# One pool of eight PSUM banks, a first product in two halves and a new schedule, in a three-stage transformer kernel on eight cores

## The chip, the cores and the metric

The kernel runs on the eight cores of one Trainium2 chip. The 64 images of the batch are shared out, eight to a core; every core runs the same program on its own images and its own copy of the weights, and the cores exchange nothing. A core has TensorE (PE: matmuls, whose results land in PSUM; PEld is its loading of weights), VectorE (DVE), ScalarE (ACT), GpSimd (POOL), SyncE (SP, which here issues all transfers) and 16 DMA engines. PSUM has eight banks of 2 KiB per partition. The metric is device microseconds of the slowest core, median of several executions; lower is better.

## The reference, cut to what matters

Per image there are 196 patches of 768 numbers. Two class rows make 198 rows of 192 channels, which the kernel holds as two tiles of T = 99 rows.

```
tokens = patches @ W_map.T + b_map ; class row ahead ; + positions     # embed
x      = layernorm over the whole image, times ln_w, plus ln_b
q,k,v  = x by head @ Wq, Wk, Wv + biases                               # 12 heads of 16
h      = tokens + softmax(q k^T / 4) v                                 # soft
h      = second class row ahead of h                                   # 198 rows
y      = layernorm(h) per row, rounded to a fixed-point grid
q,k,v  = y @ wqkv + bqkv, rounded; s = round(q k^T); z = round(s v)    # qkv, fixed: no softmax
h      = h + round(z @ wp + bp)
y      = layernorm(h) per row                                          # route
p      = softmax(y @ router_w.T + router_b); the two best of 8 experts
h      = h + (weighted sum of the two experts' y @ expert_w.T + expert_b)   # experts
```

## The kernel before, in words

**Work and tiles.** The stages of one image are `load`, `embed`, `soft`, `qkv`, `fixed`; `route` and `experts` run on units of 256 rows (eight images have 1584 rows: seven units, the last with one tile of 128). Each product that must be exact in float32 is built from parts of numbers: patches and `W_map` are split into a high and a low part (`XT_high`, `XT_low`, `W_map_high`, `W_map_low`), and a token product is three passes over six chunks of the contraction, 18 matmuls per tile of 99 rows, 36 per image (`embed.ptok0` and `embed.ptok1`). The parts come from two pieces of work per half of the chunks: a copy with rounding (`load.high0`, `load.high1`, on ACT or DVE) and a subtraction (`load.low0`, `load.low1`, on POOL or DVE); the same for the map (`setup.high_map`, `setup.low_map`).

**Steps and plan.** `step_table` lists every step with its engine (or two engines that could do it), two durations in ns, the steps that it comes after, and for PE steps the kind of PSUM tile that it fills and the step that empties it. `Plan` runs through the table once at build time. At each turn it looks for the steps that could start first and takes, on that engine, the one with the lowest rank: a rank is the image's number times `STAGGER`, less the length of the chain behind the step, plus one number per stage (`BACK`) and one per step (`EXTRA`). So these numbers, together with the durations, set the order of instructions on each engine, which engine does a step that has two, and which bank a product goes to. When the kernel runs nothing of this is decided again: every engine goes through its list in order, and waits are on semaphores that count finished steps.

**Tilings.** PE steps have three tilings of the array: `rows` (`soft.pqk`, `soft.pmx`, `soft.psc`, `fixed.psc`: two matmuls side by side on 64 rows each, lines L1116, L1171, L1194, L1205), `columns` (`soft.pz`, `fixed.pz`: four side by side on 32 columns each, L1216) and `whole`. The plan adds `SWITCH` = 95 ns to a step whose tiling differs from the one before, and lowers the rank of a step that stays in the tiling by `STAY`.

**PSUM.** Four tiles G of one bank and two tiles S of two banks (`BANKS = {"G": 4, "S": 2}`). S takes the `rows` steps and `soft.pzt`, whose results are wide; G takes the rest. A product waits until its tile's last content has been read (`vacant`, by the counters of ACT and DVE). The plan holds a product back until the steps that its reader also needs are done; the expert products 2, 3, 6 and 7 of the last three units (`LATE_IN_PAIRS`) are an exception, and go to S tiles.

**Fillers.** Where the plan sees PE idle ahead of a step, `kept_streaming` puts matmuls of ones into the step's own empty bank (L1279, two records in the trace for each); 40 such stand at the very start.

**Transfers.** All are issued by SP in one list. At the start: half 0 of the map, half 0 of image 0's patches, half 1 of the map, half 1 of the patches, then five small tensors (`addends`), the weights of stage `soft`, image 1, and the rest.

**Names for the steps below.** L1054 to L1056 are the three passes of a token product. L660 and L663 are helpers that copy and subtract for any step. `embed.tok` (L1462) adds positions to the tokens; `embed.psum` (L1100) and `embed.negmean` (L1468) make the image's mean; `setup.place` (L1772 to L1779) and `setup.pwa` (L1149) put the weights of `soft` in their places. `soft.mx` (L1512) reads the scores of `soft.pmx` (L1171); `soft.hi` and `fixed.s` are copies by ACT at L1305, `soft.p` the exponentials at L1344, `soft.nma` and `soft.nmb` the copies into `stA`. `experts.acc` (L1703) adds two experts' results to `acc`, two instructions per step; `fixed.o32` (L1586) and `fixed.H2` (L1598) close the third stage of an image. The expert weights are split into parts by seven steps, `setup.high0_e` to `setup.bias1_e`.

## Time and profile before

| | us |
|---|---|
| median of 3 runs (lowest, highest) | 329.63 (328.17, 338.62) |
| profiled execution, its own time | 326.39 |
| its span on the slowest core, core 2 | 324.6 |
| spans of the eight cores | 316.6 to 324.6 |
| PE busy on core 2 | 303.3 (93%) |
| DVE busy | 261.4 (81%) |
| ACT busy | 195.7 (60%) |
| POOL busy | 76.7 (24%) |
| DMA, mean of 16 engines | about 29% of the span |

Spans run from a core's first instruction to its last; the time of an execution is that of the slowest core with some 2 us around it. A matmul's record starts when it enters the array and ends when its result is out, so records of a stream overlap: a stream's pace is read from start to start, and "busy" counts an array that waits for its own pipeline as busy. TensorE's granted clock is 1.00 at 2.4 GHz and 0.50 at 1.2 GHz; values between are means over a stretch.

### The profile page before, as it was taken

Reading aid. Unit: us, or ns where it says so; the run is one execution under the profiler, and the core shown is the slowest. Engines: PE = TensorE matmul, PEld = TensorE weight load, DVE = VectorE, ACT = ScalarE, POOL = GpSimd, SP = SyncE. Lnnn points to the kernel's source line nnn. Section 1 sums busy time; section 2 is a strip of 40 time slices with the busy share of each in tenths; the row PEclk is TensorE's granted clock in tenths of the full one; section 3 lists DMA queues with packets and bytes.
Section 4 is the critical chain, followed back from the end, with each engine's and each line's share of the span. In section 5 each row is a group of like instructions: output and inputs, shape, how many; then the busy total and the mean of one; then the engine's idle time right before and its main releaser. Section 6 shows DMA issues by size and latency. Waiting matters only on the chain.

```text
span 324.6 us, 8553 instructions; the slowest of 8 cores (316.6 to 324.6 us)
## 1 busy us (share of the span) xinstructions
PE 303.3 (93%) x3016; PEld 247.4 (76%) x3016; DVE 261.4 (81%) x665; ACT 195.7 (60%) x381; POOL 76.7 (24%) x126
## 2 busy tenths in 40 slices
PE   8898996999999989999899799999899899999995
PEld 8896864778878867787588587677677678789895
DVE  3449899459888896788899999888977669788897
ACT  2159678628588778788954875668786372640200
POOL 7532540004432050220401431112401003001210
PEclk9999859559999999999999999999999999999999
DMA  7938320000546223220330004303442244101000
GB/s 176 288 102 260 82 78 0 2 0 8 108 64 126 45 36 39 50 48 22 47 80 9 3 2 58 67 12 37 83 58 54 50 56 94 45 3 39 6 27 29
DMA packets 29028, 19.41 MB, mean 60 GB/s; under 512 B 21787, under 2 KB 25975, under 8 KB 28987
## 3 DMA queue, kind: packets, MB, share of 16 engines
q1 hardware_dynamic: 28987, 18.87, 28.2%
q8 instruction: 25, 0.41, 0.6%
q14 instruction: 16, 0.13, 0.1%
HBM read 13.99 MB, written 3.65 MB: 54 GB/s over the span
## 4 chain that ended last, share of the span: by engine, by line
PE 53%; DVE 17%; issue 12%; ACT 7%; DMA 6%; SPq 3%; POOL 1%; DVEq 0%; ACTq 0%; POOLq 0%
PE G L1216 9%; PE S L1116 4%; PE G L1042 3%; DVE acc L1703 3%; PE G L1246 3%; PE S L1205 3%; PE S L1194 3%; PE S L1237 3%; PE G L1279 3%; DVE nm L1512 3%; PE S L1171 2%; DMA XT<-x_dram 2%; PE G L1054 2%; DVE stA L1499 2%; PE G L1092 2%
## 5 line engine op out<-in xcount | busy, mean ns | idle before, releaser
L1512 DVE TENSOR_REDUCE nm<-S 99x4 f32<-99x788 f32 x48 | 45.9, 972 | 4.4 <-PE S L1171 4.2
L1305 ACT ACTIVATE S<-S 99x792 int16<-99x792 f32 x48 | 39.3, 831 | 12.6 <-PE S L1205 12.3
L1344 ACT ACTIVATE PA<-S 99x792 f32<-99x792 f32 x48 | 38.7, 830 | 6.8 <-PE S L1194 5.9
L1499 DVE SCALAR_TENSOR_TENSOR stA<-hiA,Wa,S 128x396 fp32r<-128x396 f32 x48 | 29.3, 621 | 6.1 <-ACT hiA L1305 5.5
L1703 DVE SCALAR_TENSOR_TENSOR acc<-G,gate,acc 128x192 f32<-128x192 f32 x71 | 29.0, 415 | 4.1 <-PE G L1096 2.4
L1279 PE MATMUL G<-ones 99*99 99x99 f32 x242 | 30.2, 281 | 1.1 <-POOL ones L1789 1.1
L660 DVE CAST SB<-S 99x792 f32<-99x792 int16 x41 | 24.4, 599 | 7.5 <-ACT S L1305 3.4
L1279 PEld LDWEIGHTS G<-ones 99*99 99x99 f32 x242 | 27.2, 192 | 3.3 <-POOL ones L1789 1.1
L1054 PE MATMUL G<-W_map_high,XT_high 128*99 128x192 f32 x96 | 26.3, 274 | 1.4 <-DVE XT_low L663 1.4
L1216 PE MATMUL G<-PA,xp 99*32 99x198 f32 x384 | 24.5, 372 | 0.9 <-DVE negmean L1468 0.6
L1055 PE MATMUL G<-W_map_low,XT_high 128*99 128x192 f32 x96 | 25.1, 261 | 0.0
L1305 ACT ACTIVATE hiA<-S 128x792 fp32r<-128x792 f32 x24 | 19.5, 830 | 9.2 <-PE S L1116 9.0
L1056 PE MATMUL G<-W_map_high,XT_low 128*99 128x192 f32 x96 | 25.0, 260 | 0.0
L1116 PE MATMUL S<-xTA,Wa 64*128 64x198 f32 x192 | 23.1, 368 | 0.5 <-DVE nm L1512 0.5
L660 ACT ACTIVATE stA<-G 2x396 fp32r<-2x396 f32 x36 | 17.7, 493 | 8.9 <-PE G L1042 7.7
L1171 PE MATMUL S<-stA 64*99 64x198 f32 x192 | 20.2, 294 | 3.0 <-DVE stA L1499 1.6
L1194 PE MATMUL S<-stA 64*99 64x198 f32 x192 | 19.4, 297 | 3.0 <-ACT stA L660 1.4
L1216 PE MATMUL G<-SB,vB 99*32 99x198 f32 x384 | 21.6, 337 | 0.3 <-DVE SB L660 0.3
L1205 PE MATMUL S<-stB 64*99 64x198 bf16 x192 | 17.9, 263 | 3.1 <-DMA stB<-heads_scratch 1.2
L1171 PEld LDWEIGHTS S<-stA 64*99 64x99 f32 x192 | 13.0, 169 | 9.8 <-issue 4.4
L1116 PEld LDWEIGHTS S<-xTA,Wa 64*128 64x128 f32 x192 | 17.1, 202 | 4.1 <-issue 3.7
L1194 PEld LDWEIGHTS S<-stA 64*99 64x99 f32 x192 | 12.7, 171 | 9.3 <-issue 4.0
(210 smaller groups left out, 767.5 us busy)
## 6 DMA issues: line engine op xcount, KB each, us to landing
stB<-heads_scratch SPq DMA_DIRECT2D x128, 37.1 KB, 2.1
XT<-x_dram SPq DMA_DIRECT2D x16, 294.0 KB, 3.6
heads_scratch<-parts SPq DMA_DIRECT2D x16, 148.5 KB, 6.0
SB<-w_e_dram SPq DMA_DIRECT2D x1, 1536.0 KB
out_dram<-acc SPq DMA_DIRECT2D x6, 192.0 KB, 2.0
PA<-wmap_dram SPq DMA_DIRECT2D x2, 288.0 KB, 4.6
PA<-w_b_dram SPq DMA_DIRECT2D x1, 576.0 KB
rows<-H SPq DMA_DIRECT2D x4, 74.2 KB
```

The lines of the kernel that those rows point to most:

```text
L660: return nc.scalar.activation(dst, src, ACT.Copy) if self.key == "ACT" else nc.vector.tensor_copy(dst, src)
L1054: mm(dst, x_high[:, c, rows], w_high[:, c, columns], start=(c == 0), stop=False)
L1116: last = mm(b[:, pair, s * ROWS:(s + 1) * ROWS], Wqk[rows, g, s, :], xTA[rows, g, :], start=True, stop=True)
L1171: last = mm(s[0:T, h, t * ROWS:(t + 1) * ROWS], stA[rows, g, 0, pair, tile_rows(t)], stA[rows, g, 1, pair, :], start=True, stop=True)
L1194: last = mm(s[0:T, h, t * ROWS:(t + 1) * ROWS], stA[rows, g, 1, pair, tile_rows(t)], stA[rows, g, 0, pair, :], start=True, stop=True)
L1216: last = mm(b[32 * j:32 * j + 32, 0:n], v[:, t, 4 * g + j, :], weights[0:T, pair, j % 2, t, :], start=(t == 0), stop=(t == 1))
L1279: mm(spare, ones[:], ones[:], start=True, stop=True)
L1305: return nc.scalar.activation(dst, src, ACT.Copy, scale=scale)
L1344: nc.scalar.activation(PA[0:T, (PAIRS * i + p) % D_PARTS].rearrange("p h c r -> p h (c r)"), bank(f"soft.psc{p}", i)[0:T, :, 0:2 * ROWS], ...
L1499: v.scalar_tensor_tensor(stA[:, g, s], hiA[:, (GROUPS * i + g) % D_HIGH, :, columns], low_rows[:, s:s + 1], bank(f"soft.pqk{g}", i)[:, :, ...
L1512: v.tensor_reduce(nm[:, (GROUPS * i + g) % 2, pair], scores[:, :, :, 1:], AX.X, ALU.max, negate=True)\
L1703: v.scalar_tensor_tensor(acc[:, d, t, :], bank(f"experts.pe{u}", i)[:, o + e * W:o + (e + 1) * W], gate[:, i % D_XTC, t, 2 * q + e:2 * q + ...
```

## The change

It makes three changes to the program, and gives the planner new numbers.

- The eight banks become four tiles of two banks (`P0` to `P3`). A step of kind S takes a whole tile, a step of kind G either half. The plan chooses the bank that is free first, and of equals the one whose neighbour becomes free last. A step of kind S may have to wait for two earlier readers. The exception for the late expert products goes.
- The first image's token product is split by the contraction: `embed.ptok0` makes chunks 0 to 2 for both tiles (18 matmuls) and waits for the low parts of half 0 alone; `embed.ptok1` makes chunks 3 to 5. Its result takes both banks of a tile. The other images stay as they were, 18 matmuls per tile, and wait for both halves.
- `STAY`, `LEAN`, `STAGGER`, `BACK`, `EXTRA` and some durations in the table are new, and so the order on every engine, the choice of engine and the fillers.

The transfers at the start are the same and in the same order, as are the kinds and numbers of PE steps (397) and what they compute. The 40 matmuls of ones at the very start stay, too.

```diff
@@ step_table
-    add("embed.ptok0", "PE", (1770, 1858), "load.low0 load.low1 setup.low_map0 setup.low_map1", "G", "embed.tok")
-    add("embed.ptok1", "PE", (1770, 1858), "embed.ptok0")
+    add("embed.ptok0", "PE", (1770, 1858), "load.low0 setup.low_map0 load.low1@1", "G", "embed.tok")
+    add("embed.ptok1", "PE", (1770, 1858), "load.low1 setup.low_map1 embed.ptok0")
@@ Plan
-BANKS = {"G": 4, "S": 2}
-LATE_IN_PAIRS, LATE_UNITS = [f"experts.pe{u}" for u in (2, 3, 6, 7)], 3
+BANKS = 8
-    SWITCH, STAY, LEAN = 95.0, 2160.17, {"DVE": 44.13}
-    STAGGER, WINDOW = 29671.43, 100.0
+    SWITCH, STAY, LEAN = 95.0, 21140.26, {"DVE": 137.49}
+    STAGGER, WINDOW = 31447.91, 100.0
...
-        held = {k: list(others(k, emptied_by)) for k, (_, _, emptied_by, _) in steps.items() if emptied_by and not self.late(*k)}
+        held = {k: list(others(k, emptied_by)) for k, (_, _, emptied_by, _) in steps.items() if emptied_by}
...
-                    times = []
-                    for b, holder in enumerate(holders[fills]):
-                        if holder is None:
-                            times.append((0.0, b))
-                        elif steps[holder][2] in end:
-                            times.append((end[steps[holder][2]], b))
-                    if not times:
+                    emptied = [0.0 if h is None else end.get(steps[h][2], math.inf) for h in holders]
+                    if fills == "S":
+                        at, slot = min((max(emptied[b:b + 2]), b) for b in range(0, banks, 2))
+                    else:
+                        _, _, slot = min((max(at + self.WAKE[e], start), -emptied[b ^ 1], b) for b, at in enumerate(emptied))
+                        at = emptied[slot]
+                    if at == math.inf:
                         continue
@@ tower
-        tiles = {"G": [ps(f"G{i}", [128, 512]) for i in range(BANKS["G"])],
-                 "S": [ps(f"S{i}", [128, 2, 512]) for i in range(BANKS["S"])]}
+        tiles = [ps(f"P{i}", [128, 2, 512]) for i in range(BANKS // 2)]
...
-                if plan.filled_before[step, i]:
-                    filler, image = plan.filled_before[step, i]
+                for filler, image in sorted(plan.filled_before[step, i]):
                     pe.wait_ge(*done(emptied_by[filler], image))
...
+            def tokens(i, k):
+
+                pe.wait_ge(*done(f"load.low{k}", i))
+                g = bank("embed.ptok0", i) if k else vacant("embed.ptok0", i)
+                if i == 0:
+                    for t in (0, 1):
+                        last = three_passes(g[0:T, t, 0:W], tile_rows(t), range(3 * k, 3 * k + 3))
+                else:
+                    pe.wait_ge(*done("load.low1", i))
+                    last = three_passes(g[0:T, k * W:(k + 1) * W], tile_rows(k), range(KC))
+                last.then_inc(pe_done["embed"], 1)
```

How the order moves is shown at three places. Rows of the changed kernel carry its own line numbers, some lines off those of before.

**The start, DVE.** The first rows after the clearing of `vB`, up to the first image's tokens; before:

```order
L660 CAST XT_high<-XT 128x3x196
L663 TENSOR_TENSOR XT_low<-XT,XT_high 128x3x196 x2
L663 TENSOR_TENSOR W_map_low<-PA,W_map_high 128x576
L1440 TENSOR_TENSOR addend<-addend,acc 99x384
L1446 TENSOR_REDUCE Wa<-ident 128x1
L1447 TENSOR_REDUCE Wa<-ident 128x1
L1462 SCALAR_TENSOR_TENSOR tok,rowsum<-G,addend 99x384
```

and of the change:

```order
L659 TENSOR_TENSOR XT_low<-XT,XT_high 128x3x196
L659 TENSOR_TENSOR W_map_low<-PA,W_map_high 128x576
L656 CAST XT_high<-XT 128x3x196
L659 TENSOR_TENSOR W_map_low<-PA,W_map_high 128x576
L1440 TENSOR_TENSOR addend<-addend,acc 99x384
L1446 TENSOR_REDUCE Wa<-ident 128x1
L1447 TENSOR_REDUCE Wa<-ident 128x1
L1464 SCALAR_TENSOR_TENSOR tok,rowsum<-P,addend 99x384
```

DVE now makes both low parts of the map, and of the patches the low part of half 0 and the high part of half 1. ACT makes the high part of half 0, and POOL, where the first low part of the map stood, the low part of half 1.

**The start, PE.** The rows that follow the first image's 36 matmuls; before:

```order
L1279 MATMUL G<-ones 99x99 x8
L1100 MATMUL G<-rowsum,ones 99x1
L1279 MATMUL G<-ones 99x99 x2
L1149 MATMUL G<-hiA 64x64 x6
L1279 MATMUL G<-ones 99x99
L1106 MATMUL G<-sqs,ones_not 99x1
L1107 MATMUL G<-sqs,ones 99x1
L1159 MATMUL G<-hiA 64x32 x6
L1279 MATMUL G<-ones 99x99 x9
L1042 MATMUL G<-ident,xp 128x99 x6
L1279 MATMUL S<-ones 99x99 x4
L1116 MATMUL S<-xTA,Wa 128x198 x8
```

and of the change, up to the first of image 1's token matmuls:

```order
L1149 MATMUL P<-hiA 64x64 x6
L1100 MATMUL P<-rowsum,ones 99x1
L1159 MATMUL P<-hiA 64x32 x6
L1279 MATMUL P<-ones 99x99 x4
L1106 MATMUL P<-sqs,ones_not 99x1
L1107 MATMUL P<-sqs,ones 99x1
L1279 MATMUL P<-ones 99x99 x3
L1052 MATMUL P<-W_map_high,XT_high 99x192
```

The placing of weights (L1149) goes ahead of the first mean (L1100). Image 1's 36 token matmuls, which stood behind image 0's first products of `soft` (L1116), now stand ahead of them, with image 0's turned rows between the two halves; of 24 fillers 7 are left.

**The middle, PE.** The stretch in which `fixed` of images 0 and 1 meets `soft` of images 3 and 4 (L1205 and L1171 and L1194 are `rows`, L1216 is `columns`, the others `whole`); before:

```order
L1205 MATMUL S1<-stB 99x198 x4
L1216 MATMUL G2<-PA,xp0 32x198 x8
L1205 MATMUL S0<-stB 99x198 x4
L1216 MATMUL G0<-SB,vB0 32x198 x8
L1237 MATMUL S1<-Wa,zA 99x68 x6
L1205 MATMUL S0<-stB 99x198 x4
L1216 MATMUL G3<-SB,vB0 32x198 x8
L1205 MATMUL S1<-stB 99x198 x4
L1171 MATMUL S0<-stA 99x198 x4
L1279 MATMUL G1<-ones 99x99 x3
L1246 MATMUL G1<-Wp,zB 99x192 x6
```

and of the change:

```order
L1205 MATMUL P2<-stB 99x198 x4
L1205 MATMUL P3<-stB 99x198 x4
L1216 MATMUL P1<-SB,vB0 32x198 x8
L1279 MATMUL P1<-ones 99x99
L1216 MATMUL P1<-SB,vB0 32x198 x8
L1194 MATMUL P2<-stA 99x198 x4
L1194 MATMUL P3<-stA 99x198 x4
L1194 MATMUL P0<-stA 99x198 x4
L1194 MATMUL P1<-stA 99x198 x4
L1246 MATMUL P2<-Wp,zB 99x192 x6
L1038 MATMUL P2<-ident,nms 98x99 x4
```

Steps of one tiling now stand together more often, over four wide tiles in place of two. Over the whole list of 397 PE steps the tiling changes 249 times before and 192 times now; within the first 100 steps it is 61 and 41.

**The expert weights, DVE.** Around image 0's last scores (L1512) and image 1's first parts (L1499, `stA`); before:

```order
L660 CAST We_low<-SB 128x1544
L1485 SCALAR_TENSOR_TENSOR xp<-xn,rstdA,lnb 99x24x16
L1512 TENSOR_REDUCE nm<-S 99x4
L663 TENSOR_TENSOR We_high<-SB,We_low 64x1544
L1499 SCALAR_TENSOR_TENSOR stA<-hiA,Wa,S 128x396
L663 TENSOR_TENSOR We_low<-SB,We_high 128x1544
L1499 SCALAR_TENSOR_TENSOR stA<-hiA,Wa,S 128x396 x2
```

and of the change:

```order
L1464 SCALAR_TENSOR_TENSOR tok,rowsum<-P,addend 99x384
L659 TENSOR_TENSOR We_low<-SB,We_high 128x1544
L656 CAST We_low<-SB 128x1544
L1469 TENSOR_SCALAR negmean<-P 99x1
L656 CAST We_high<-SB 64x1544
L659 TENSOR_TENSOR We_high<-SB,We_low 64x1544
L1500 SCALAR_TENSOR_TENSOR stA<-hiA,Wa,P 128x396
L656 CAST stA<-P 2x396
```

Four pieces of the expert weights now stand in one block on DVE, with only a mean between; one of the four was ACT's, and the second copy of image 0's last maxima into `stA` (`soft.nmb2`), which ACT did, follows the block on DVE.

## Rows read from the trace of the kernel before

**Rows 1.** Cores: span of each and mean granted TensorE clock.

```profile
core 2: 324.6 us, clock 0.958
core 6: 316.6 us, clock 0.977
```

**Rows 2.** Windows, core 2: us; PE, PEld, DVE, ACT, POOL busy (count); PEclk, DMA, GB/s.

```profile
30.00:80.00 50.00, 44.62 (x373) 34.66 (x374) 38.86 (x73) 33.99 (x66) 12.27 (x12) 0.73 0.14 42
80.00:300.00 220.00, 211.59 (x2247) 168.59 (x2246) 187.67 (x498) 145.74 (x281) 47.28 (x59) 1.00 0.29 49
```

**Rows 3.** Windows, core 6, the same columns.

```profile
30.00:80.00 50.00, 44.20 (x438) 35.10 (x436) 43.29 (x83) 35.34 (x68) 15.82 (x15) 0.86 0.18 50
```

**Rows 4.** Timeline of PE, start: start us, duration us, instruction [idle before, releaser].

```profile
1.13 10.49 PE L1279 MATMUL G<-ones 99*99 99x99 f32 x80 [1.13 <-POOL ones L1789]
13.03 0.30 PE L1054 MATMUL G<-W_map_high,XT_high 128*99 128x192 f32 x1 [1.41 <-DVE XT_low L663]
...
16.20 0.25 PE L1056 MATMUL G<-W_map_high,XT_low 128*99 128x192 f32 x1
...
17.69 0.26 PE L1100 MATMUL G<-rowsum,ones 99*99 99x1 f32 x2
...
18.31 0.57 PE L1149 MATMUL G<-hiA 97*64 97x64 f32 x12
...
23.09 1.61 PE L1116 MATMUL S<-xTA,Wa 64*128 64x198 f32 x16
```

**Rows 5.** Timelines of ACT, DVE and POOL, start.

```profile
9.41 0.69 ACT L660 ACTIVATE XT_high<-XT 128x588 fp32r<-128x588 f32 x1 [5.02 <-DMA XT<-x_dram]
...
4.53 0.77 DVE L660 CAST XT_high<-XT 128x588 fp32r<-128x588 f32 x1 [2.05 <-DMA XT<-x_dram]
...
10.14 2.00 DVE L663 TENSOR_TENSOR XT_low<-XT,XT_high 128x588 fp32r<-128x588 f32 x1 [4.04 <-ACT XT_high L660]
...
16.50 0.56 DVE L1462 SCALAR_TENSOR_TENSOR tok<-G,addend 99x384 f32<-99x384 f32 x1 [2.31 <-PE G L1056]
...
10.11 1.41 POOL L663 TENSOR_TENSOR W_map_low<-PA,W_map_high 128x576 fp32r<-128x576 f32 x1
...
14.96 0.20 POOL L1779 COPY Wa<-ident 128x12 f32<-128x12 f32 x1
```

**Rows 6.** Timeline of PE, 238 to 241 us.

```profile
238.14 0.25 PE L1096 MATMUL G<-Wb_low,xTB_low 97*99 97x192 f32 x1
238.32 0.37 PE L1205 MATMUL S<-stB 64*99 64x198 bf16 x4
238.62 0.90 PE L1216 MATMUL G<-SB,vB 99*32 99x198 f32 x16
239.32 0.89 PE L1216 MATMUL G<-PA,xp 99*32 99x198 f32 x16
240.14 0.37 PE L1205 MATMUL S<-stB 64*99 64x198 bf16 x4
```

**Rows 7.** Waits of PE: us in total, times, longest us.

```profile
PE S L1171 <- DVE nm L1512: 1.1, 2, 0.6
...
PE S L1205 <- ACT S L1305: 0.7, 1, 0.7
PE S L1205 <- DVE nm L1512: 0.7, 1, 0.7
PE S L1194 <- DVE nm L1512: 0.6, 1, 0.6
...
PE S L1116 <- DVE nm L1512: 0.5, 1, 0.5
```

**Rows 8.** Timeline of DVE: the last sums, one `first` multiply, one piece of weights.

```profile
320.96 1.64 DVE L1703 SCALAR_TENSOR_TENSOR acc<-S,gate,acc 128x192 f32<-128x192 f32 x4
...
309.44 0.22 DVE L663 TENSOR_TENSOR same<-same,earlier 128x128 bf16<-128x128 bf16 x1
...
46.44 1.76 DVE L663 TENSOR_TENSOR We_high<-SB,We_low 64x1544 fp32r<-64x1544 f32 x1
```

More of the change, by code:

```diff
@@ L1 @@
+import math
 from contextlib import ExitStack
@@ L139, in step_table @@
     add("qkv.rstd", "POOL", (675, 710), "qkv.var")
[L140 to L142 removed]
+    add("qkv.x2a", "DVE", (580, 674), "qkv.rstd qkv.pxT-1")
+    add("qkv.x2", "DVE", (265, 361), "qkv.x2a")
+    either("qkv.twice", {"ACT": (200, 315), "DVE": (142, 237)}, "qkv.x2")
     add("qkv.pxT", "PE", (350, 573), "qkv.twice", "G", "qkv.xT")
@@ L179, in step_table @@
     add("route.rstd", "POOL", (665, 700), "route.var")
-    add("route.x3", "DVE", (590, 680), "route.rstd route.pxT-1")
-    either("route.twice", {"ACT": (160, 280), "DVE": (120, 215)}, "route.x3")
+    add("route.x3", "DVE", (580, 674), "route.rstd route.pxT-1")
+    either("route.twice", {"ACT": (200, 310), "DVE": (132, 227)}, "route.x3")
     add("route.pxT", "PE", (411, 670), "route.twice", "G", "route.xT")
@@ L337, in __init__ @@
         self.kind = {k: fills for k, (_, fills, _, _) in steps.items() if fills}
-        free = dict.fromkeys(self.order, 0.0)
+        free = {e: self.BEGIN.get(e, 0.0) for e in self.order}
         tiling = None
-        holders = {kind: [None] * n for kind, n in banks.items()}
+        holders = [None] * banks
         end = {}
@@ L380, in __init__ @@
             if fills:
-                self.bank[k], self.filled_before[k] = slot, holders[fills][slot]
-                holders[fills][slot] = k
+                taken = range(slot, slot + (2 if fills == "S" else 1))
+                self.bank[k], self.filled_before[k] = slot, {holders[b] for b in taken} - {None}
+                for b in taken:
+                    holders[b] = k
             for f in followers.get(k, ()):
@@ L409, in named @@
         name, _, other = name.partition("@")
-        if other.isdigit() and place < int(other):
+        if other.isdigit() and place < int(other) or other == "first" and place:
             return name, -1
@@ L424, in home @@
     def home(self, step, place, fills):
-        return "S" if self.late(step, place) else fills
-    def late(self, step, place):
-        return step in LATE_IN_PAIRS and place >= units_of(self.images) - LATE_UNITS
+        return "S" if (step, place) == ("embed.ptok0", 0) else fills
     def needed(self, step, place):
@@ L616, in bank @@
         def bank(step, i):
-            tile = tiles[plan.kind[step, i]][plan.bank[step, i]]
-            return tile[:, 0, :] if plan.late(step, i) else tile
+            pair, half = divmod(plan.bank[step, i], 2)
+            return tiles[pair] if plan.kind[step, i] == "S" else tiles[pair][:, half, :]
         Wqk = Wa[:, 0:GROUPS * 4 * PART].rearrange("p (g s m) -> p g s m", g=GROUPS, s=2)
@@ L1295, in _ @@
                 name, k = numbered(step)
-                for need in first_need.pop(name, ()):
+                for need in first_need.pop(step if step in first_need else name, ()):
                     pe.wait_ge(*need)
```

101 lines of the change are left out of this document (47 added, 54 removed).

## The prediction

> **What bounds the kernel now.** I read the cores first, then busy times by stretch, then the timelines of the start, and last what PE waits for. The cores run the same program, yet core 6 ends 8.0 us ahead of core 2 [rows 1]. The windows say where: from 30 to 80 us core 6 has a mean granted clock of 0.86 and core 2 of 0.73 [rows 2, 3]. As the clock has two levels, 0.73 over 50 us means 27 us at 1.2 GHz, and 0.86 means 14 us; so 13 us more at the lower level cost 8.0 us, or 0.6 us each. From 80 to 300 us the clock stays at 1.00 and PE is busy 211.6 of 220 us, against 187.7 on DVE and 145.7 on ACT [rows 2]. So there the pace of PE's stream sets the time, and all that PE can gain by waiting less is the 8.4 us that are left. Ahead of 80 us PE has more idle time per us (5.4 in 50) and the clock is low; ahead of 13 us it only runs fillers [rows 4].
>
> **The sum is made against the profiled execution**, 326.39 us with a span of 324.6. The median of the runs shown, 329.63, is 1.0% above it, and I carry that factor to the end.
>
> **1. The start.** The 40 matmuls of ones stay first in PE's list and end at 1.13 + 10.49 = 11.6 us [rows 4]. So the split doesn't let the first half begin when its data are ready, but at 11.6. Its 18 matmuls take 1.6 us (36 took 13.03 to 16.20, 0.09 each [rows 4]), to 13.2. The second half needs image data that have landed at 9.41 [rows 5]. DVE's copy takes 0.77, to 10.2; then POOL subtracts for the patches (1.41, as beside DVE now) while DVE subtracts for the map (2.00, what a subtraction beside POOL's took) [rows 5], to 12.2. So it follows the first half without a wait and ends at 14.8; the tokens start at 14.9 in place of 16.50 [rows 5]. The mean (L1100) now stands behind the placing of weights, which needs POOL's `place`: done at 15.16 [rows 5], plus 0.5 for the placing [rows 4], gives 15.7 in place of 17.69 [rows 4]. So far 1.6 to 2.0 us. Then image 1's token product, 36 x 0.09 = 3.2 us of PE, stands ahead of image 0's first product of `soft`, which was at 23.09 [rows 4], and takes most of it back: that product starts 0.1 to 0.7 us earlier. But those 3.2 us of work now lie where fillers stood, and are missing later. **Lower end 0.1 us, upper end 0.1 + 3.2 = 3.3; I take 1.7**, the middle, as up to 80 us the bound changes between PE and the readers. ACT's and POOL's exchanged subtractions and copies cost nothing as long as the transfer at 9.41 lands last; if it landed earlier, POOL's 1.41 would be the end, within the same range.
>
> **2. Fewer changes of tiling.** 249 changes become 192, 57 fewer, of which 20 fall in the first 100 steps. What one costs: the last matmul of a `whole` step starts at 238.14 and the next step, in `rows`, at 238.32, 0.18 us in place of 0.09. Two `columns` steps follow each other in 0.70 us (238.62 to 239.32), and one followed by `rows` takes 0.82 (239.32 to 240.14), 0.12 more [rows 6]. Three in four of the changes that go are between `rows` and `whole`, so 0.09. The 37 behind the first 100 steps stand where PE is the bound and count in full; of the 20 ahead I count half. (37 + 10) x 0.09 = **4.2 us. Lower end 0** (PE waits for a reader just as long), **upper end 57 x 0.12 = 6.8**. A change that isn't made costs nothing itself, so no loss stands here; a loss would come by waits, below.
>
> **3. Waits for wide tiles.** Four tiles that serve `rows` steps in place of two: a wide tile is refilled 5.2 PE steps after its last filling on average, 4.2 before (counted in the two orders). Waits of an S product that end when DVE has read maxima or ACT has copied scores are such waits: 1.1 + 0.7 + 0.7 + 0.6 + 0.5 = 3.6 us [rows 7]. **I take half, 1.8; lower end 0, upper end 3.6.** In exchange narrow tiles are refilled after 5.1 steps, 7.8 before; I cost that at nothing. Its cover is that a narrow tile's reader is short (L1462 takes 0.56 us [rows 5]) beside five steps of PE; if readers stood behind other work, each such wait would cost what stands in rows 7.
>
> **4. The end.** Behind the last image's `H2` DVE has 22 steps of sums left, 24 before. Two steps are four instructions of 0.41 [rows 8], 1.6 us. Three multiplications by `earlier`, 0.22 each [rows 8], stand there in place of one: 0.4 back. **1.2 us, with ends of 0 and 1.6.** The late expert products lose their own tiles, and 44 fillers stand ahead of two of the last products; DVE has its chain of gates to do in that time, so I cost this at nothing.
>
> DVE gives ten steps to ACT, off the path in both lists. The two waits that a wide tile may have cost nothing where both readers are long done.
>
> Sum: 1.7 + 4.2 + 1.8 + 1.2 = 8.9 us. 326.39 - 8.9 = 317.5, and by the factor 329.63 / 326.39 = 1.0099 this is **320.6 us**. The terms' ends give 0.1 to 15.3 us, or 314 to 329.5.
>
> **The rivals.**
>
> *A. The saved changes come back as waits.* Then PE isn't the bound it seems: it waits in its pipeline for readers. For it: DVE is 85% busy from 80 to 300 us (187.7 of 220), and a planned order that presses PE together leaves DVE no room. Against it: 8.4 us of idle time in 220 [rows 2]. Only terms 1 and 4 stay, 2.9 us: 323.5, or 326.7.
>
> *B. The clock stays up early.* Image 1's products are ahead of time, and 6 or 7 fillers stand ahead of three early products that had one at most. If the other cores had core 6's early stretch, 8.0 us more would go [rows 1]: 308.6, or 311.7. Against it: seven of eight cores had a lower mean clock than core 6, and which one has it is not decided by the program.
>
> *C. Slower, by the block of expert weights on DVE.* Four pieces of up to 1.76 us [rows 8] stand together, 7 us. Behind them stands the copy that image 0's last scores on PE wait for, and behind those scores in PE's list all of image 1's. Until then PE has two `columns` steps (0.70 each [rows 6]), two steps of L1116 (1.61 for two [rows 4]) and some 0.5 us of small ones, 3.5 us, so it stands for 3.5 us. The kernel before has a like stall near 50 us, and its clock is low for 27 us in that stretch [rows 2]; if this one brings as much again, 27 x 0.6 = 16 us come on top: 317.5 + 3.5 + 16 = 337.0, or 340.3. It decides from (8.9 - 3.5) / 0.6 = 9 us more at the lower level; up to there the change is still no loss. Against it: the same pieces, only spread, stand there now, and the fillers named above are put in just this stretch. The Trainium skill's page "TensorE: Matmul & The Clock Gate" (Part 1, on the second failure mode, the cycling of a PSUM queue) says that a stream of matmuls which goes round its banks with a short idle time at each turn falls to the lower clock again and again. By that rule a pool in which every product cycles through all eight banks could fall also in the middle, and from 10 of the 220 us at the lower level on the time would be as in C; I give it 0.02 of C's chance. This trace does not agree: between 80 and 300 us the kernel goes round six tiles with 8.4 us of idle time and is granted 1.00 throughout [rows 2].
>
> *D. The split does nothing.* The fillers end at 11.6 whatever the split does, as said; without any gain from it, term 1 is at its lower end: 319.1, or 322.3, inside my range.
>
> **How the numbers follow.** My forecast with D inside it has 0.52, A 0.24, B 0.15, C 0.09. About 2% is what a measurement of this kernel can tell from no change: 323.0 and 336.2 us. The forecast lies below 323.0 except where terms 2 and 3 are near their lower ends (0.10 of its 0.52), B does wholly, A lies between: faster 0.42 + 0.15 = 0.57, same 0.10 + 0.24 = 0.34, slower 0.09. The range reaches from just below B (311) to the upper end of the terms and a little beyond A (330); it leaves out C and the far side of B.
>
> **What the profile will show.** Term 1: PE's first token matmul right behind the fillers, at 10 to 11.6 us, the second half without a gap, the tokens on DVE near 15. Term 2: the same PE work from 80 us on in fewer us at clock 1.00; PE busy as now or more. If instead PE's idle time there goes above 12 us, A holds. Term 3: waits of wide products for maxima and score copies below 2 us in total. Term 4: from the last `H2` to the end about 1 us less than now. The prediction is wrong by C if the clock of most cores from 30 to 80 us is below 0.6, by B if it is above 0.85, and wrong in its main step if PE's stream from 80 us on isn't some 4 us shorter.

## The result, and the profile of the changed kernel

The changed kernel takes **341.63 us** (median of 4, 338.71 to 347.26), the kernel before 328.9 beside it: a ratio of **1.037, 95% interval 1.033 to 1.041**. It is slower, against a forecast of 320.6 us, and outside the range of 311 to 330. A ratio leaves out executions in which the cores of one die run at a lower clock than those of the other, or that are over 1.5% longer than the kernel's fastest; as most experiments below act on the clock itself, their plain medians are given too.

The cores first, as in [rows 1]: the changed kernel's fastest and slowest, and one between.

```profile
core 7: 329.8 us, clock 0.943
core 0: 331.7 us, clock 0.933
core 1: 336.9 us, clock 0.913
```

Every core is longer and has a lower mean clock than before (0.952 to 0.977 there). At two levels, 0.913 of 336.9 us means 59 us at 1.2 GHz on core 1, against 27 on core 2 before, and 0.943 means 38 on core 7. The windows, to be read beside [rows 2] (core 1, the same columns):

```profile
13.00:30.00 17.00, 13.37 (x132) 11.84 (x130) 8.99 (x21) 9.75 (x24) 7.58 (x15) 0.87 0.80 242
30.00:80.00 50.00, 45.08 (x392) 37.59 (x392) 37.09 (x65) 29.86 (x57) 12.76 (x10) 0.70 0.09 25
80.00:300.00 220.00, 207.18 (x2169) 166.94 (x2166) 177.95 (x467) 150.98 (x293) 44.68 (x54) 0.95 0.23 48
```

Two things are new. From 80 to 300 us PE stands for 12.8 us where it stood for 8.4, and the clock, 1.00 there before, is 0.95 (0.98 on three of the cores). From 13 to 30 us it is 0.87 where core 2 before had 1.00 and PE was busy for 16.49 us, not 13.37. By the trace's record of the granted clock, new stretches at the lower level begin near 112 and 184 us on all eight cores, near 144 and 202 on five, and near 18 on four; before, one core has one between 80 and 300 us, at 297, and three cores (0, 1 and 5) have one that begins at 12 to 13 us.

What happens ahead of the stretch at 114 us shows in short windows of core 1 (same columns), and, below them, in the timeline of DVE, POOL and PE (start us, duration us, [idle before, releaser]):

```profile
107.00:110.80 3.80, 3.35 (x37) 2.89 (x36) 3.77 (x9) 2.93 (x6) 3.65 (x4) 1.00 0.65 111
110.80:112.40 1.60, 0.29 (x5) 0.13 (x2) 1.60 (x3) 1.29 (x3) 1.24 (x2) 1.00 0.39 64
112.40:114.40 2.00, 2.00 (x19) 1.70 (x20) 2.00 (x5) 1.20 (x5) 1.74 (x2) 1.00 0.47 78
114.40:121.20 6.80, 6.80 (x52) 5.39 (x53) 5.52 (x8) 3.04 (x7) 0.00 (x0) 0.50 0.23 47
```

```profile
108.74 3.21 POOL L659 TENSOR_TENSOR XT_low<-XT,XT_high 128x588 fp32r<-128x588 f32 x2 [0.15 <-ACT XT_high L656]
...
108.88 1.57 DVE L1486 SCALAR_TENSOR_TENSOR xp<-xn,rstdA,lnb 99x384 f32<-99x384 f32 x1
...
110.37 1.79 DVE L659 TENSOR_TENSOR xTB_low<-xTB,xTB_high 128x198 fp32r<-128x198 f32 x2
...
112.09 0.14 DVE L1469 TENSOR_SCALAR negmean<-P 99x1 f32<-99x1 f32 x1
...
112.38 0.33 PE L1125 MATMUL P<-xTB_high,Wb_high 128*128 128x198 f32 x1 [1.31 <-DVE negmean L1469]
```

PE has nothing to do from 110.8 to 112.4: its next product needs `xTB_low` as input and, as tile, the bank that `negmean` empties, and both stand in DVE's list behind `xp`, which takes 1.57 us while POOL subtracts beside it (0.61 alone). The second of the two instructions of `xTB_low` is drawn out in the same way (1.5 us in place of 0.35). One stall of 1.3 us; two us later the clock is at half for 6.8 us, in which PE is busy all the time. The stretch at 186.1 us on core 1 has the same look, behind a stall of 1.2 us; here it is the subtraction of maxima (0.17 us alone) that takes 0.95 beside POOL:

```profile
183.48 0.99 POOL L1758 TENSOR_TENSOR xn<-xn,lnw 99x384 f32<-99x384 f32 x1
183.55 0.95 DVE L1519 TENSOR_TENSOR nms<-nm,nms 99x8 fp32r<-99x8 f32 x1
...
184.56 0.55 PE L1038 MATMUL P<-ident,nms 99*98 99x99 f32 x4 [1.23 <-DVE nms L1519]
```

**PE's stream taken apart.** I matched every step of PE in the trace with its place in the plan, and put each wait down to what ended last by the trace's times: the reader that empties its tile, or an input. Us up to the start of the last product's last matmul, slowest core against slowest core; the counts of tiling changes include those that matmuls of ones make, and "inside steps" is what the steps take beyond their short durations at full clock, which the lower clock lengthens:

| | before, core 2 | changed, core 1 | difference |
|---|---|---|---|
| changes of tiling (256, 201) | 26.8 | 21.5 | -5.3 |
| waits and gaps ahead of steps | 33.8 | 44.6 | +10.8 |
| inside steps | 26.8 | 33.2 | +6.4 |
| matmuls of ones | 23.3 | 23.6 | +0.3 |

And the waits behind 13 us by cause (what ended more than 0.45 us ahead of the step counts to none of them):

| us | narrow tile not empty | wide tile not empty | input not ready |
|---|---|---|---|
| before, core 2 (core 6) | 1.2 (1.2) | 10.7 (11.4) | 12.5 (10.2) |
| changed, core 1 (core 7) | **10.2** (10.6) | 8.1 (8.6) | 16.3 (17.0) |

A wait stands whole under what ended last, even where an input had ended just before. Counted only from the last input on, narrow tiles hold PE for 6.3 us on core 1, against 1.2 on core 2 before.

### The profile page after: what moved, and what is told of

Its sections match the earlier page's. It is cut to its first block, busy times and chain, and to the rows that moved or that the text cites. A ratio compares the mean times of both kernels' runs of the same rounds, so it can differ in the third digit from the quotient of the medians.

```text
span 336.9 us, 8584 instructions; the slowest of 8 cores (329.8 to 336.9 us)
## 1 busy us (share of the span) xinstructions
PE 309.8 (92%) x3020; PEld 258.1 (77%) x3020; DVE 256.3 (76%) x658; ACT 198.8 (59%) x392; POOL 78.5 (23%) x122
## 4 chain that ended last, share of the span: by engine, by line
PE 60%; DVE 16%; issue 9%; ACT 7%; POOL 3%; DMA 3%; SPq 1%; DVEq 0%; ACTq 0%; POOLq 0%
PE P L1216 9%; PE P L1038 5%; PE P L1246 5%; PE P L1116 5%; PE P L1092 3%; PE P L1171 3%; PE P L1279 3%; PE P L1194 3%; PE P L1237 3%; PE P L1205 3%; DMA lnb<-ln_b_dram 3%; DVE nm L1513 2%; DVE acc L1704 2%; PE P L1052 2%; PE P L1093 2%
## 5 line engine op out<-in xcount | busy, mean ns | idle before, releaser
L1513 DVE TENSOR_REDUCE nm<-P 99x4 f32<-99x788 f32 x48 | 44.6, 969 | 10.5 <-PE P L1171 10.4
L1305 ACT ACTIVATE S<-P 99x792 int16<-99x792 f32 x48 | 39.6, 829 | 9.9 <-PE P L1205 9.6
L1344 ACT ACTIVATE PA<-P 99x792 f32<-99x792 f32 x48 | 37.8, 832 | 9.0 <-PE P L1194 8.6
L1704 DVE SCALAR_TENSOR_TENSOR acc<-P,gate,acc 128x192 f32<-128x192 f32 x91 | 37.3, 416 | 6.6 <-PE P L1096 4.6
L1279 PE MATMUL P<-ones 99*99 99x99 f32 x270 | 32.1, 279 | 2.2 <-POOL ones L1790 1.1
L1279 PEld LDWEIGHTS P<-ones 99*99 99x99 f32 x270 | 29.8, 192 | 4.6 <-POOL ones L1790 1.1
L1500 DVE SCALAR_TENSOR_TENSOR stA<-hiA,Wa,P 128x396 fp32r<-128x396 f32 x48 | 29.1, 616 | 3.5 <-ACT hiA L1305 2.7
L1052 PE MATMUL P<-W_map_high,XT_high 128*99 128x192 f32 x96 | 27.2, 284 | 0.7 <-DVE XT_low L659 0.4
L1053 PE MATMUL P<-W_map_low,XT_high 128*99 128x192 f32 x96 | 26.1, 272 | 0.0
L1216 PE MATMUL P<-SB,vB 99*32 99x198 f32 x384 | 23.3, 357 | 2.1 <-DVE SB L656 1.2
L1216 PE MATMUL P<-PA,xp 99*32 99x198 f32 x384 | 22.9, 353 | 2.2 <-ACT PA L1344 1.7
L1116 PE MATMUL P<-xTA,Wa 64*128 64x198 f32 x192 | 24.3, 387 | 0.2 <-DVE nm L1513 0.2
L1171 PE MATMUL P<-stA 64*99 64x198 f32 x192 | 19.3, 308 | 2.2 <-DVE nm L1513 0.9
L1194 PE MATMUL P<-stA 64*99 64x198 f32 x192 | 17.7, 295 | 3.6 <-DVE stA L656 1.9
L1116 PEld LDWEIGHTS P<-xTA,Wa 64*128 64x128 f32 x192 | 18.3, 216 | 3.1 <-issue 2.6
L659 POOL TENSOR_TENSOR XT_low<-XT,XT_high 128x588 fp32r<-128x588 f32 x10 | 14.8, 1488 | 22.0 <-ACT XT_high L656 21.9
```

Source lines behind the costliest of these rows:

```text
L1052: mm(dst, XT_high[:, c, rows], W_map_high[:, c], start=(c == 0), stop=False)
L1116: last = mm(b[:, pair, s * ROWS:(s + 1) * ROWS], Wqk[rows, g, s, :], xTA[rows, g, :], start=True, stop=True)
L1171: last = mm(s[0:T, h, t * ROWS:(t + 1) * ROWS], stA[rows, g, 0, pair, tile_rows(t)], stA[rows, g, 1, pair, :], start=True, stop=True)
L1216: last = mm(b[32 * j:32 * j + 32, 0:n], v[:, t, 4 * g + j, :], weights[0:T, pair, j % 2, t, :], start=(t == 0), stop=(t == 1))
L1279: mm(spare, ones[:], ones[:], start=True, stop=True)
L1305: return nc.scalar.activation(dst, src, ACT.Copy, scale=scale)
```

## The experiments

Theory: the changes of tiling do go, but PE waits longer in their place, above all for narrow tiles; and the short stalls let the clock fall where it had not. Rivals: the waits alone are the loss and the clock only rides along; the pool or the split does it by itself.

**1. Matmuls of ones in two stalls of the middle** (`a_mid`): ahead of a step, n of them go into the tile that the step `of` is the next to fill.

```diff
+MORE = {('embed.pxT0', 4): (('embed.pxT0', 4), 8),
+        ('soft.pnm2', 5): (('soft.pnm2', 5), 7)}
...
                     kept_streaming(step, i, plan.fillers(step, i))
+                if (step, i) in MORE:
+                    of, n = MORE[step, i]
+                    kept_streaming(*of, n)
```

> The changed kernel with 15 more matmuls of ones, 8 ahead of embed.pxT0 of image 4 and 7 ahead of soft.pnm2 of image 5, in the two places (near 111 and 183 us) where PE stands for 1.2 to 1.5 us and all eight cores then show 3 to 7 us at the lower clock. Theory 1, the lower clock that short stalls bring is most of the loss: the lower level near 112 and 184 us goes, 10 to 13 us of it, and at 0.34 us each (the spread of the changed kernel's own cores: 21 us more at the lower level on core 1 than on core 7, 7.1 us more span) to 0.5 this gives back 3.5 to 6.5 us: 1.018 to 1.027 of the kernel before, where the changed kernel is at 1.037. Theory 2, the waits themselves are the loss and the clock only rides along: PE's stream is as late as ever, 1.035 to 1.04.

Measured: 333.58 us, **1.017 (1.013 to 1.022)**. The stretches near 112 and 184 us are gone on all eight cores, and one core has any between 80 and 300 us. Core 2 from 80 to 300 us:

```profile
80.00:300.00 220.00, 207.71 (x2254) 169.08 (x2253) 183.20 (x482) 152.52 (x297) 44.79 (x54) 1.00 0.23 49
```

PE is busy for no longer than in the changed kernel (207.71, 207.18), so nothing was won on waits; but it does 2254 instructions in the window in place of 2169 (30 of the 85 more are the added matmuls' own records). Fifteen matmuls that compute nothing give back 2%. The rival falls: the clock is a loss of its own.

**2. Matmuls of ones in the gaps of the start** (`a_early`): the same hook, another table.

```diff
+MORE = {('embed.ptok1', 0): (('embed.psum', 0), 3), ('setup.pwa', 0): (('embed.psum', 0), 6), ('embed.psq', 0): (('embed.psq', 0), 2),
+        ('embed.ptok0', 1): (('embed.ptok0', 1), 3), ('embed.psq', 1): (('soft.pmx0', 0), 10), ('soft.pmx3', 0): (('soft.pnm0', 0), 3),
+        ('soft.pqk2', 0): (('soft.pnm0', 0), 3), ('soft.pnm2', 0): (('soft.pnm2', 0), 4), ('embed.psq', 2): (('embed.psq', 2), 9)}
```

> The changed kernel with 43 more matmuls of ones in nine gaps of PE between 12 and 52 us, each no longer than the gap it stands in. Theory 1 (clock): the lower level that begins at 18 and at 29 us (10 to 14 us of it) goes or gets shorter, and image 1's token product takes 1.6 us a half again in place of 2.9; 4 to 7 us less, 1.016 to 1.025 of the kernel before. Theory 2 (waits): the fillers change nothing, 1.035 to 1.04, or stand in the way of steps that would have been ready (43 x 0.17 = 7 us of PE at most): up to 1.06.

Measured: 331.63 us, **1.011 (1.008 to 1.014)**, 2.6% back, more than expected. Six of eight cores have no lower level ahead of 60 us, though all still have 7 to 24 us of it between 80 and 300; core 6 from 13 to 80 us:

```profile
13.00:30.00 17.00, 16.42 (x189) 15.18 (x189) 9.90 (x22) 10.76 (x26) 7.58 (x15) 1.00 0.83 244
30.00:80.00 50.00, 45.51 (x517) 37.93 (x519) 45.14 (x85) 36.86 (x70) 17.45 (x16) 0.97 0.14 38
```

**3. Both** (`a_both`, the two tables together).

> The changed kernel with the matmuls of ones of both runs, the 15 near 111 and 183 us and the 43 between 12 and 52 us. If each set takes away its own stretch at the lower clock, the two gains add: 1.037 - 0.020 - 0.026 = 0.991 of the kernel before (0.983 to 1.000), with less than 12 us at the lower level on most cores. Rival, the second set only moves where the clock falls (near 133 and 191 us, as some cores of the early set alone show): 1.005 to 1.015.

Measured: 326.61 us against 328.19, **0.9915 (0.987 to 0.996)**, or 0.995 by the plain medians: the two gains add as expected. With 58 more matmuls of ones the changed schedule is about even with the kernel before, or a little ahead.

**4. The mirror: the kernel before without those of its start** (`b_nofill`).

```diff
+EMPTY = [("embed.psum", 0), ("setup.pwa", 0), ("embed.psq", 0), ("embed.pxT0", 0), ("soft.pqk0", 0)]
...
-                    kept_streaming(step, i, plan.fillers(step, i))
+                    kept_streaming(step, i, 0 if (step, i) in EMPTY else plan.fillers(step, i))
```

> The kernel before without the 24 matmuls of ones that stand in five places between 16 and 23 us; their time is then idle, since the steps behind them wait for readers. The changed kernel has seven there. Theory 1, it is these missing ones that let the clock fall near 18 us and run the next product at half speed: a new stretch of 3 to 10 us at the lower level begins between 17 and 30 us on most cores, 1.5 to 5 us more, 1.005 to 1.016 of the kernel before. Theory 2, the early fall comes of the changed order alone: no new stretch, 0.995 to 1.003.

Measured: 332.23 us, **1.015 (1.007 to 1.022)**, with a new stretch of 3.4 or 6.8 us that begins at 20 to 23 us on all eight cores. That is not all of the loss: four cores also have a new stretch of 10.2 us near 180 us, where nothing had been changed. Core 4 from 13 to 30 us, where PE's busy time is that of the changed kernel:

```profile
13.00:30.00 17.00, 13.43 (x137) 11.85 (x136) 9.24 (x20) 9.49 (x22) 4.51 (x13) 0.90 0.71 228
```

**5. The kernel before with the same kind of fillers between 30 and 56 us** (`b_early`).

```diff
+MORE = {('soft.pmx3', 0): (('soft.pnm0', 0), 4), ('soft.pqk2', 0): (('soft.pnm0', 0), 3), ('soft.psc1', 0): (('embed.pxT0', 1), 4),
+        ('soft.psc2', 0): (('embed.pxT0', 1), 2), ('soft.pmx0', 1): (('soft.pnm2', 0), 7), ('soft.pmx2', 1): (('soft.pnm0', 1), 3),
+        ('soft.psc4', 0): (('soft.pnm0', 1), 9)}
```

> The kernel before with 32 more matmuls of ones in seven gaps of PE between 30 and 56 us, ahead of products that wait for maxima, for scores or for the split maxima. Theory 1 (clock): the 27 to 31 us at the lower level of most cores fall to core 6's 14 or below; core 6 ended 6 to 8 us ahead, so 0.975 to 0.985 of the kernel before. Theory 2: the clock falls for the waits of image 0 and 1 whatever stands in the gaps, 0.995 to 1.01.

Measured: 329.81 us, **1.004 (0.999 to 1.010)**, a miss. The falls at 32 and 42 us went; the longest, at 52 us, stayed on all cores (1.9 us of waiting for `soft.k` were left ahead of it), and four cores got a new one at 184 us, behind stalls that are there in the kernel before too.

**6. The kernel before with one pool** (`b_pool`): each engine's order unchanged, only the banks.

```diff
+            if self.kind[k] == "S" and not self.late(*k):
+                _, slot = min((max(emptied[b:b + 2]), b) for b in range(0, 8, 2))
+                taken = (slot, slot + 1)
+            else:
+                _, _, slot = min((max(at, start), -emptied[b ^ 1], b) for b, at in enumerate(emptied))
+                taken = (slot,)
```

> The kernel before, every engine's order as it was, with the eight banks as one pool: each product takes the bank (wide ones the pair) that by the plan came free first. By my term 3 waits for wide tiles shrink: 1.8 us less, 0 to 3.6, so 0.989 to 1.000 of the kernel before. Rival: narrow tiles, now refilled sooner, wait for readers that stand behind other work, PE gets new short stalls in the middle and the clock falls there as in the changed kernel: 1.01 to 1.03, with a granted clock below 1.00 between 80 and 300 us.

Measured: 334.7 us against 328.09, **1.012 (1.003 to 1.020)**, or 1.020 by the plain medians (the ratio is that of two executions): the rival. On core 4 waits for wide tiles fell from 11.4 us (core 6 before) to 4.5, more than my term 3 hoped for, but those for narrow tiles rose from 1.2 to **9.2** and those for inputs from 10.2 to 13.1. In sum that is 26.8 us, where the kernel before has 22.8 (core 6) and 24.4 (core 2) and the changed kernel 34.6 (core 1): the pool by itself moves waits from wide tiles to narrow ones and adds 2 to 4 us. The rest comes with the new order; no run has that order with the old tiles. Stretches at the lower clock begin at 163 to 187 us on four cores, in the middle, and on the other four only at 292 to 298.

**7, 8. Another choice of bank, the orders unchanged**: in the changed kernel (`a_slack`) and in `b_pool` (`b_slack`).

```diff
+SPARE = 600.0
...
-                _, _, slot = min((max(at, start), -emptied[b ^ 1], b) for b, at in enumerate(emptied))
+                _, _, slot = min((max(at + SPARE, start), -emptied[b ^ 1] if at + SPARE <= start else at, b) for b, at in enumerate(emptied))
```

> The changed kernel, every engine's order as it is, with another choice of bank for the same products: a narrow product takes a bank that by the plan has been empty for 0.6 us at least, or the one empty longest. In the trace of the changed kernel PE's waits for a narrow tile are 10 us (1.2 in the kernel before). Theory 1, this choice is what costs: they fall to 3 or 4, one or two of the middle's clock falls go with them; 5 to 10 us less, 1.007 to 1.022 of the kernel before. Theory 2, the readers are the limit (DVE): the waits come back at wide tiles and at data, 1.030 to 1.040.

> The kernel before, every engine's order as it was, with the eight banks as one pool as in b_pool but the choice of a_slack. In b_pool waits for wide tiles fell from 11 to 4.5 us, but those for narrow ones rose from 1.2 to 9.2. With banks that have been empty for a while the first gain stays and the second loss goes: 4 to 6 us less, 0.980 to 0.990 of the kernel before. Rival, the waits saved come back as waits for data, or the clock falls in the middle as it did in b_pool: 0.997 to 1.012.

Measured: `a_slack` 343.29 us (337.43 to 343.81), where the changed kernel has 341.63 (338.71 to 347.26): no better. Narrow-tile waits fell from 10.2 to 5.9 us on core 1, and waits for inputs rose from 16.3 to 18.4. All waits and gaps together stayed as they were. The clock falls near 184 us on all eight cores, near 200 on six and near 112 on five, and on three near 274, where it hadn't. `b_slack` 333.63 us (328.85 to 334.73) against 328.19, no gain that shows: narrow 3.8, wide 4.8, but inputs 14.5 on core 2. So a bank that comes free sooner hands most of the wait on to the reader's next result. What PE waits for in these places is the readers' pace; the tile is only where it shows first.

**9. The split undone** (`a_nosplit`), and **10. undone where the clock stays up** (`a_all_nosplit`: `a_all`, below, without the fillers around the split).

```diff
-                if i == 0:
-                    for t in (0, 1):
-                        last = three_passes(g[0:T, t, 0:W], tile_rows(t), range(3 * k, 3 * k + 3))
-                else:
-                    pe.wait_ge(*done("load.low1", i))
-                    last = three_passes(g[0:T, k * W:(k + 1) * W], tile_rows(k), range(KC))
+                pe.wait_ge(*done("load.low1", i))
+                if i == 0:
+                    pe.wait_ge(*done("setup.low_map1"))
+                dst = g[0:T, k, 0:W] if i == 0 else g[0:T, k * W:(k + 1) * W]
+                last = three_passes(dst, tile_rows(k), range(KC))
```

> The changed kernel with image 0's token product whole again (both halves of the contraction behind the second load and map, one token tile after the other). By my term 1 the split is worth 0.5 to 1.7 us at the start: 1.038 to 1.042 of the kernel before. Rival: with the split PE stands between the halves and behind them, 1.2 us ahead of the placing of weights, and the clock falls near 18 us on four of eight cores; a product in one piece holds the clock there, 1.022 to 1.034.

> a_all with image 0's token product whole again, and without the matmuls of ones that filled the gap between its halves (3, and 4 of the 6 behind it). Here the clock stays up, so the split's own worth shows. By my term 1 the tokens come 1.6 us later without it: 0.993 to 0.997 of the kernel before, where a_all is at 0.991. Rival: image 0 is not what the end waits for once PE has image 1's product to do, and the split is worth nothing: 0.989 to 0.992, the spans of the cores at 1.00 at 319.8 to 320.5 as in a_all.

Measured: 1.037 (1.029 to 1.045), just the changed kernel's; and 0.994 (0.987 to 1.001), the ratio of two executions of twelve (plain medians 331.68 and 328.72 us), which decides nothing. The traces say more. In `a_all` the mean's product starts at 15.4 to 16.6 us and image 0's first product of `soft` at 22.8 to 24.1. Without the split they start at 16.3 to 16.5 and 23.7 to 24.0 on seven cores; on the eighth the clock fell at 12.5 us. On the average of these cores the split is worth 0.3 us there, as the placing of weights, the mean and image 1's token product stand between.

**11, 12. Both kernels at a steady clock** (`a_all`, `b_all`): more matmuls of ones in the stalls that were left.

`a_all` is `a_both` and these entries:

```diff
+        ('soft.pz0', 1): (('embed.pxT1', 2), 8), ('route.pxT', 3): (('experts.pe7', 1), 8), ('route.pxT', 5): (('route.pxT', 5), 4),
+        ('fixed.pz2', 5): (('fixed.pz2', 5), 4), ('soft.psc0', 4): (('soft.psc0', 4), 4)
```

`b_all` is `b_early` with 16 in place of 7 ahead of `soft.pmx0` of image 1, `FIRST_FILLERS` 48 in place of 40, and these:

```diff
+        ('soft.pqk1', 1): (('embed.pxT0', 2), 4), ('soft.pnm2', 3): (('soft.pnm2', 3), 5), ('fixed.psc4', 1): (('embed.ptok0', 6), 5),
+        ('route.pxT', 1): (('route.pxT', 1), 6), ('fixed.psc1', 4): (('qkv.pqk0', 6), 4), ('soft.pzt', 2): (('soft.pnm1', 3), 3),
+        ('route.pxT', 5): (('route.pxT', 5), 5)
```

> a_both with 28 more matmuls of ones in five stalls that are left in it: ahead of soft.pz0 of image 1 (8), route.pxT of units 3 (8) and 5 (4), fixed.pz2 of image 5 (4) and soft.psc0 of image 4 (4). The slowest cores of a_both end at 326 to 327 us with 15 to 21 us at the lower clock, six of whose stretches begin near 52, 188, 196 and 260 us; cores with under 7 us end at 319 to 321.5. If most cores now stay under 7 us: 0.975 to 0.986 of the kernel before. Rival: the added matmuls lengthen PE's stream as much as the clock gives back, or the falls move elsewhere: 0.988 to 1.000.

> The same treatment for the kernel before: 73 more matmuls of ones in its fourteen longest stalls of PE (16 of them ahead of soft.pmx0 of image 1, where it stands longest), and 48 in place of 40 at the start. Theory 1, the changed schedule is itself the longer one and the kernel before gains as much from a steady clock: its cores fall from 27 to 31 us at the lower level to under 12, 0.965 to 0.982, so ahead of a_all. Theory 2, the kernel before had little to gain, its falls near 52 us stay as in b_early: 0.99 to 1.01, so behind a_all, and the changed schedule is the shorter one at a steady clock.

Measured: `a_all` **0.991 (0.988 to 0.995)**, 327.25 us against 328.13, or 0.997 by the plain medians, in its rival's range and no better than `a_both`; `b_all` **0.985 (0.981 to 0.989)**, 322.76 us, between its two theories and the fastest of all, ahead of both kernels. The cores of `a_all` and then of `b_all` (two at the full clock each, and the slowest):

```profile
core 0: 319.8 us, clock 1.000
core 1: 320.4 us, clock 1.000
...
core 4: 322.8 us, clock 0.988
```

```profile
core 1: 320.6 us, clock 0.984
...
core 4: 317.2 us, clock 1.000
core 7: 316.8 us, clock 1.000
```

Their windows from 80 to 300 us on core 0, again `a_all` first:

```profile
80.00:300.00 220.00, 211.65 (x2255) 174.32 (x2248) 181.81 (x494) 145.73 (x286) 42.76 (x54) 1.00 0.23 47
```

```profile
80.00:300.00 220.00, 216.08 (x2270) 174.16 (x2269) 187.39 (x505) 144.72 (x279) 44.77 (x58) 1.00 0.24 46
```

With the clock at 1.00 in both, the changed schedule is still 3 us longer (319.8 to 320.4 against 316.8 to 317.2). Taken apart as above, core 0 of `a_all` against core 4 of `b_all`: changes of tiling -5.6, waits +10.4, inside steps -3.5, matmuls of ones +1.3, +2.6 in all. Inside steps it is -3.5 here and +6.4 in the table above, where the clock falls: a difference of 9.9. So of the 12.3 us between the slowest cores (336.9 - 324.6) about 3 are the schedule's own, and some 9 the clock. The two don't have the same fillers, so this division holds to a us or two. A second pair agrees: two cores of `a_mid` that have 14.8 us at the lower level end at 320.5 and 320.6 us, and core 6 of the kernel before, with 14.7, at 316.6. Each of these cores is also as fast, within 1 us, as the cores at the full clock above: some 15 us at the lower level, nearly all ahead of 60 us, cost no more than the fillers that take them away.

## Why the prediction was wrong

The sum said -8.9 us; the profiled spans say +12.3. Two of its steps failed. Terms 2 and 3 counted saved PE time as time and narrow tiles "at nothing", but PE's waits grew by 10.8 us, more than the changes of tiling gave back (5.3). And the clock, 1.00 from 80 to 300 us, was taken to stay, but new stalls let it fall there on all eight cores; filling two of them gave back 2%. Step by step:

- **What bounds the kernel: the other step that failed.** Right that PE's stream sets the time behind 80 us. Wrong to read 1.00 from 80 to 300 us [rows 2] as a property of the kernel: it is a property of that order's stalls. The price of the lower clock, 0.6 us each by [rows 1], was too high for what followed: 21 us more on core 1 than on core 7 cost 7.1 us of span, 0.34 each, and in `a_mid` core 7 has 23 us more than core 0 and is 10.7 longer, 0.46 each.
- **Term 1, the start** (-1.7, ends -0.1 and -3.3). The mean's product came as worked out, at 15.4 us (15.7 forecast). The tokens came even earlier, at 14.0 and not 14.9, but that is luck of the core: the opening fillers, put at 11.6 us by one core, end at 10.3 here, and at 10.1 to 11.6 over the cores of both kernels. The second half did not follow without a gap: from start to start PE stands 0.6 us between the halves and 1.2 us behind them, with few fillers. The clock falls near 18 us on four cores, and a half of image 1's token product takes 2.9 us in place of 1.6; on core 1 image 0's first product of `soft` starts 1.2 us *later* than on core 2 before (24.3 for 23.09 [rows 4]). Where the clock held until then it starts at 22.5 to 22.7 us, against 22.4 to 23.1 on such cores before, so nothing was gained there either. I had seen that this work "now lies where fillers stood", and had counted only the work as missing, not what the fillers did for the clock. Experiments 2 and 4 show that the clock falls there without them, and what filling gives back.
- **Term 2, changes of tiling** (-4.2). It came: -5.3 in the trace, 55 changes fewer at some 0.1 us. But not as time: PE waits instead. That is rival A, and its test came true (12.8 us of idle time from 80 to 300 us, above 12). I gave it 0.24 for 8.4 us of idle time that PE "could gain", and should have read the other side of that number: with DVE at 188 of 220 us, PE was close behind its readers, and a shorter stream catches up with them.
- **Term 3, the tiles: the first step that failed.** By the measure of [rows 7] waits for wide tiles are 1.0 + 0.9 + 0.7 + 0.4 + 0.2 = 3.2 us on core 1, 0.4 less than before where 1.8 was forecast, and not below the 2 us named as the sign; by the table of causes, which counts other readers too, they fell by 2.6. "Narrow tiles are refilled after 5.1 steps, 7.8 before; I cost that at nothing": waits that end with a narrow tile rose by **9 us** (1.2 to 10.2), and `b_pool` shows it with the order held (1.2 to 9.2). Not all of it is loss: in `b_pool` most came out of wide tiles, and in `a_slack` waits for inputs took part of it over. The cover that I named, a short reader beside five steps of PE, is not one: the reader is short but late, as `negmean` above, 0.14 us long and behind the 1.79 us of `xTB_low` on DVE. The text had the condition, "if readers stood behind other work", and didn't look for it.
- **Term 4, the end** (-1.2). From the last projection's start to the last product is 33.6 us where it was 32.6: +1.0. The tiles that the late expert products gave up "at nothing" did cost next to nothing: one of these products waits 0.9 us for the sum of another unit, at the end of core 1, where before two had waited 0.5 and 0.6, and PE's waits behind the last projection are 2.2 us in both kernels. What differs there is two products less and 14 matmuls of ones more (50 for 36); whether these are the +1.0, no run shows.

```profile
331.99 1.12 PE L1279 MATMUL P<-ones 99*99 99x99 f32 x10 [0.69 <-DVE acc L1704]
```

- **Rival B** has a slip in its sum: 317.5 - 8.0 is 309.5 and not 308.6, or 312.6 by the factor, which lies inside the range and not just below it. What it named did not come: from 30 to 80 us the clock is 0.70 to 0.76 on the eight cores.
- **Rival C** had the sign and a size near it (340.3 us, at 0.09), but not the mechanism. The block on DVE stalls PE for 1.9 us ahead of `soft.psc4` where 3.5 were forecast, and the clock from 30 to 80 us is 0.70 on core 1, not below 0.6: little beyond the 0.73 of before. What came is short stalls in other places. The page "TensorE: Matmul & The Clock Gate" of the Trainium skill (Part 1, the second failure mode) says that frequent short idle times of a stream that cycles through PSUM banks let the clock fall again and again. With the pool the clock did fall in the middle, on all cores of the changed kernel and on four of `b_pool`; to give that 0.02 of a small chance was too little. Yet the bank's cycling as such is not what the runs point to: `a_slack` took 4.3 us of narrow-tile waits away and kept most of the falls, and `a_mid` took two of them away with the banks as they were.
- **Rival D** holds for the split (0.3 us).
- **The range** went down to terms that were too good, and up only to their failing. It had no case in which saved work turns into stalls *and* the clock answers, which is where A and C meet.

What stays open: how much of the added waiting is the new order's without the pool, which of DVE's and POOL's changed orders makes the inputs late (for the two stalls that `a_mid` filled, the trace points to the second item of the last section, but no run takes it away), and why at equal stalls one core's clock falls and another's doesn't.

## What to carry to other kernels

Where an engine is some 95% busy, look at how far it is ahead of its readers before counting saved work as saved time; a shorter stream only catches up with them. A tile that is refilled sooner costs what its reader's *queue* holds, not what its reader takes. And where PE has a steady clock, treat its short gaps as loaded: list them for the new order, and put matmuls that compute nothing into those that can't be closed (here 15 of them were worth 2%, and 81 more than the kernel before has made it 1.5% faster).

## What the runs showed of the hardware that was not expected

- A single gap of 1.2 to 1.5 us in a stretch in which PE is otherwise busy was followed by 3.4 to 6.8 us at 1.2 GHz, in the same places on all eight cores; with the gap filled the fall didn't come. But the kernel before has gaps of 0.7 and 1.2 us close together near 180 us without one, and `b_early`, which moved the same gaps in time, got falls there on four cores, as did `b_nofill`. Length of idle time alone doesn't decide it.
- DVE instructions that read two operands from SBUF can take far longer beside POOL's tensor operations: `xp` 0.61 us alone and 1.57 beside them, the subtraction of maxima (L1519) 0.17 and 0.95, half of `xTB_low` 0.35 and 1.5; one that reads PSUM, the maximum at L1513, takes 0.97 both ways. The "GPSIMD Engine Reference" of the Trainium skill (Specifications) names contention of POOL with DVE instructions that have two SBUF inputs; the trace agrees. Against what the same instructions take elsewhere, this adds 6.0 to 6.5 us to DVE on the cores of the changed kernel, and 3.0 to 4.3 before. It stands ahead of both stalls that `a_mid` filled: 1.0 us in `xp` and 1.2 in `xTB_low` before the one of 1.3 us, 0.6 in `xTB_low` and 0.8 in the subtraction of maxima before the one of 1.2. By that it could be the whole of these two stalls, though not of the loss; no run takes it away.
